# Channels by index in the head, three stores for each tile, and first expert rows loaded by GpSimd, in the third layer of a four-layer kernel

**Profiler page.** How to read it: one execution, slowest core, us unless ns; L and a number is a source line. 1 busy time by engine, 2 the same in 40 slices (tenths; PEclk the granted TensorE clock), 3 DMA queues, 4 the chain that set the end, 5 groups by cost and what they waited for, 6 DMA issues and landing times.

```text
span 867.1 us, 13078 instructions
## 1 busy us (share of the span) xinstructions
PE 736.5 (85%) x4450; PEld 450.7 (52%) x4451; DVE 433.3 (50%) x1105; ACT 321.9 (37%) x659; POOL 208.7 (24%) x246
## 2 busy tenths in 40 slices
PE   5999899896999999999999979449999887258882
PEld 2544676342444444545776536237677446157771
DVE  2677353454320203445787247136666647247763
ACT  4342334435442424124666554313233664111120
POOL 0275000775100000020000015302222115734441
PEclk9999999998999999999999989759999999669996
DMA  9994001151152401032560084845674101112224
GB/s 363 409 213 113 13 25 37 47 44 6 37 96 62 85 18 31 19 57 45 82 112 4 3 364 113 187 72 110 116 139 73 50 0 34 53 49 66 59 64 145
DMA packets 89157, 78.37 MB, mean 90 GB/s; under 512 B 8593, under 2 KB 85034, under 8 KB 88208
## 3 DMA queue, kind: packets, MB, share of 16 engines
q1 hardware_dynamic: 83504, 67.91, 32.0%
q0 software_dynamic: 5600, 9.77, 5.3%
HBM read 53.09 MB, written 26.12 MB: 91 GB/s over the span
## 4 chain that ended last, share of the span: by engine, by line
PE 66%; DVE 8%; DMA 7%; ACT 6%; issue 5%; SPq 4%; POOL 3%; DVEq 1%; POOLq 0%; ACTq 0%
PE ps L1584 13%; DMA work<-xg 5%; SPq L2213 4%; PE ps L872 3%; POOL xg L734 3%; PE ps L887 3%; PE ps L888 3%; PE ps L1237 2%; PE ps L1693 2%; PE ps L1228 2%; PE ps L984 2%; PE ps L998 2%; PE ps L986 2%; PE ps L542 2%; PE ps L184 2%
## 5 line engine op out<-in xcount | busy, mean ns | idle before, releaser
L1584 PE MATMUL ps<-work,wb 128*128 128x512 f32 x256 | 112.3, 592 | 0.0
L734 POOL DMA_INDIRECT xg<-work,slots x80 | 82.5, 1031 | 80.3 <-DVE work L658 35.8
L1584 PEld LDWEIGHTS ps<-work,wb 128*128 128x128 f32 x256 | 47.7, 190 | 55.9 <-issue 55.8
L2423 ACT ACTIVATE work<-ps,work 128x128 f32<-128x128 f32 x96 | 27.4, 368 | 92.5 <-PE ps L2307 92.5
L1809 ACT ACTIVATE work<-ps,cols 128x512 f32<-128x512 f32 x32 | 22.0, 686 | 94.3 <-PE ps L1584 94.3
L745 POOL DMA_INDIRECT work<-yg,slots x32 | 32.3, 1011 | 80.4 <-DMA yg<-work 71.0
L1213 POOL DMA_INDIRECT yg<-work x39 | 37.9, 971 | 48.0 <-DVE work L1286 37.3
L2285 POOL DMA_INDIRECT yg<-work,wb x24 | 23.4, 973 | 103.5 <-DVE work L2489 103.5
L2498 DVE TENSOR_TENSOR work<-ps,wb 128x512 f32<-128x512 f32 x64 | 42.0, 681 | 10.9 <-PE ps L2330 10.7
L1261 ACT ACTIVATE work<-ps 128x256 f32<-128x256 f32 x39 | 14.9, 383 | 85.1 <-PE ps L1228 85.1
L1844 ACT ACTIVATE work<-ps 128x1024 f32<-128x1024 f32 x32 | 32.7, 1022 | 34.5 <-PE ps L1668 34.4
(11 more groups left out here) (340 smaller groups left out, 1612.5 us busy)
## 6 DMA issues: line engine op xcount, KB each, us to landing
wa<-in_w SPq DMA_DIRECT2D x1, 7680.0 KB, 21.8
wa<-in_w SPq DMA_DIRECT2D x1, 6144.0 KB, 18.0
work<-parts_k SPq DMA_DIRECT2D x30, 192.0 KB
work<-parts_r SPq DMA_DIRECT2D x24, 192.0 KB
wa<-parts_q SPq DMA_DIRECT2D x18, 192.0 KB
wa<-parts_k SPq DMA_DIRECT2D x18, 192.0 KB
parts_k<-work SPq DMA_DIRECT2D x24, 128.0 KB, 2.5
wa<-yg SPq DMA_DIRECT2D x12, 256.0 KB, 4.0
```

The costliest lines, as they stand in the source:

```text
L734: eng.indirect_dma_start(xg[L], bass.IndirectOffsetOnAxis(ap=slots[:, k, t:t + 1], axis=0), rows, None, bounds_check=SLOTS[L] - 1, oob_is_ ...
L1584: mm = eng.matmul(bank(H_BANK[o]), tern[nm][:, k * 512 + o * P:k * 512 + (o + 1) * P], src[k], start=(k == 0), stop=(k == 3))
```

**Starting point.**

| what | value |
|---|---|
| time, median of 3 runs | 866.31 us (864.81 to 869.9) |
| the profiled execution, its own time | 869.04 us |
| its span | 867.1 us |
| TensorE busy | 736.5 us (85%) |
| VectorE busy | 433.3 us (50%) |
| ScalarE busy | 321.9 us (37%) |
| GpSimd busy | 208.7 us (24%) |
| mean granted clock of TensorE | 0.939 of full speed |
| DMA moved | 78.37 MB, mean 90 GB/s |

**Task.**

```python
xs = jnp.pad(x, ((0, 0), (1, 0), (0, 0)))[:, :-1]
xx = xs - x
xk = x + xx * time_maa_k          # xv, xr, xg alike
r = (xr @ w_r.T).reshape(Bs, Ts, H, N).transpose(0, 2, 1, 3)
k = (xk @ w_k.T).reshape(Bs, Ts, H, N).transpose(0, 2, 3, 1)
v = (xv @ w_v.T).reshape(Bs, Ts, H, N).transpose(0, 2, 1, 3)
g = jax.nn.silu(xg @ w_g.T)
w = jnp.exp(-jnp.exp(time_decay))
...
def step(state, inp):             # a scan over chunks of 32 tokens
    rr, kk, vv = inp
    y = rr @ kk * Wmat @ vv + rr @ state * wb
    state = ws * state + kk * wk @ vv
    return (state, y)
...
y = y * ln_g + ln_b               # after a norm within each head
return (y * g) @ w_o.T
```

**Patch.** The columns of r's and k's weights (and the decay's column for each channel) are permuted on the host, so that the 128 partitions hold the channels by index in the head first and by head second. The DRAM copies become `(part, 128, tokens)`, and one transfer stores two or three parts of a tile: three transfers for each tile instead of eight, with the same bytes. SyncE issues them when the last of their parts is made, and loads the first pack after the second tile's stores instead of after the fourth's. The first three tiles of expert rows are loaded by GpSimd, after its scatters have landed, with semaphores of their own (`begun2`); the later ones stay with SyncE. The two products that depend on the order of channels follow it: `kw` is indexed by (c h), and the mask of the state is a new table `same` with ones, with a plain product in place of a scaled one.

```diff
-        parts2 = {m: [work[:, 3072 * a + k * 1024:3072 * a + (k + 1) * 1024].bitcast(BF16) for k in range(3)]
-                  for a, m in enumerate("rk")}
+        parts2_all = {m: work[:, 3072 * a:3072 * (a + 1)].bitcast(BF16).rearrange("p (n t) -> p n t", n=3)
+                      for a, m in enumerate("rk")}
+        parts2 = {m: [parts2_all[m][:, n, :] for n in range(3)] for m in "rk"}
...
-        pd2 = {m: nc.dram_tensor(f"parts2_{m}", (n, HD, H, N), BF16, kind="Internal").ap()
+        pd2 = {m: nc.dram_tensor(f"parts2_{m}", (n, P, N), BF16, kind="Internal").ap()
                for m, n in (("r", 5), ("k", 3))}
...
+        begun2 = [sem(f"x2_begun{k}") for k in range(3)]
...
-            wk = wkt.rearrange("p (o h c) -> p o h c", o=1, c=1).broadcast_to([P, 4, H, HD])
+            wk = wkt.rearrange("p (o c h) -> p o c h", o=1, c=1).broadcast_to([P, 4, HD, H])
             for n in range(2):
                 eng.wait_ge(pe.sem, pe.at(f"t{n}"))
-                eng.tensor_tensor(kw[:, n * T:(n + 1) * T].rearrange("p (b h c) -> p b h c", h=H, c=HD),
-                                  bank(U2_BANK[f"t{n}"]).rearrange("p (b h c) -> p b h c", h=H, c=HD), wk, ALU.mult)\
+                eng.tensor_tensor(kw[:, n * T:(n + 1) * T].rearrange("p (b c h) -> p b c h", h=H, c=HD),
+                                  bank(U2_BANK[f"t{n}"]).rearrange("p (b c h) -> p b c h", h=H, c=HD), wk, ALU.mult)\
                    .then_inc(st.sem, 1)
-            same = tab("grp").rearrange("p (o c) -> p o c", o=1).broadcast_to([P, 4, P])
+            same = tab("same").rearrange("p (o c) -> p o c", o=1).broadcast_to([P, 4, P])
             for n in range(2):
                 eng.wait_ge(pe.sem, pe.at(f"s{n}"))
-                eng.scalar_tensor_tensor(out=s0_half[n].rearrange("p (b c) -> p b c", c=P),
-                                         in0=bank(U2_BANK[f"s{n}"]).rearrange("p (b c) -> p b c", c=P),
-                                         scalar=float(HD), in1=same, op0=ALU.mult, op1=ALU.mult).then_inc(st.sem, 1)
+                eng.tensor_tensor(s0_half[n].rearrange("p (b c) -> p b c", c=P),
+                                  bank(U2_BANK[f"s{n}"]).rearrange("p (b c) -> p b c", c=P), same, ALU.mult)\
+                   .then_inc(st.sem, 1)
...
             def out(m, n, at, i):
-                eng.dma_start(pd2[m][at].rearrange("d h t -> h d t")[:, :, i * T:(i + 1) * T],
-                              tile(parts2[m][n], i)).then_inc(parts2_out[i], 16)
+                ts = slice(i * T, (i + 1) * T)
+                eng.dma_start(pd2[m][at:at + n].rearrange("n c t -> c n t")[:, :, ts],
+                              parts2_all[m][:, 0:n, ts]).then_inc(parts2_out[i], 16)
 
             def pack(b):
                 for r in range(3):
                     rows = slice(r * 3 * HD, (r + 1) * 3 * HD)
                     for m, src in enumerate((pd2["r"][r:r + 3], pd2["k"][0:3])):
-                        eng.dma_start(pk2[b % 2][rows, m], src[:, :, :, b * SEQ:(b + 1) * SEQ]
-                                      .rearrange("j d h t -> (j d) h t")).then_inc(packed2[b % 2], 16)
+                        eng.dma_start(pk2[b % 2][rows, m], src[:, :, b * SEQ:(b + 1) * SEQ]
+                                      .rearrange("j (d h) t -> (j d) h t", h=H)).then_inc(packed2[b % 2], 16)
...
             for i in range(NT):
-                for m in "rk":
-                    eng.wait_ge(ac.sem, ac.at(f"1{m}{i}"))
-                    out(m, 0, 0, i)
-                    if m == "r":
-                        out(m, 0, 3, i)
-                for m in "rk":
-                    eng.wait_ge(ac.sem, ac.at(f"2{m}{i}"))
-                    out(m, 1, 1, i)
-                    if m == "r":
-                        out(m, 1, 4, i)
+                eng.wait_ge(ac.sem, ac.at(f"2r{i}"))
+                out("r", 2, 3, i)
                 for m in "rk":
                     eng.wait_ge(dv.sem, dv.at(f"3{m}{i}"))
-                    out(m, 2, 2, i)
-            eng.wait_ge(parts2_out[0], 16 * 8)
-            pack(0)
+                    out(m, 3, 0, i)
+                if i == 1:
+                    eng.wait_ge(parts2_out[0], 16 * 3)
+                    pack(0)
             for i in range(1, NT):
-                eng.wait_ge(parts2_out[i], 16 * 8)
+                eng.wait_ge(parts2_out[i], 16 * 3)
             pack(1)
-            eng.wait_ge(scattered[2], 16 * NTOK)
-            for m in range(3):
-                load(m)
...
             values(0)
+            eng.wait_ge(scattered[2], 16 * NTOK)
+            for k in range(3):
+                eng.dma_start(x_in[2][k], xg[2][k * P:(k + 1) * P, :]).then_inc(begun2[k], 16)
             values(1)
...
             def turn(m):
-                eng.wait_ge(loaded2[m % 3], 16 * (m // 3 + 1))
+                if m < 3:
+                    eng.wait_ge(begun2[m], 16)
+                else:
+                    eng.wait_ge(loaded2[m % 3], 16 * (m // 3))
...
             for i in range(NT):
-                eng.wait_ge(parts2_out[i], 16 * 8)
+                eng.wait_ge(parts2_out[i], 16 * 3)
...
     t["grp"] = (j // HD == q // HD) / HD
+    t["same"] = j % H == q // HD
...
+    by = _np.arange(P).reshape(H, HD).T.reshape(-1)
...
-         "r2": a["L2_attn_w_r"].T, "k2": a["L2_attn_w_k"].T, "v2": a["L2_attn_w_v"], "g2": a["L2_attn_w_g"].T,
+         "r2": a["L2_attn_w_r"].T[:, by], "k2": a["L2_attn_w_k"].T[:, by], "v2": a["L2_attn_w_v"], "g2": a["L2_attn_w_g"].T,
...
-         "td_ch": rows(_np.repeat(a["L2_attn_time_decay"], HD), 1), "ln_g": rows(a["L2_attn_ln_g"], 1),
+         "td_ch": rows(_np.tile(a["L2_attn_time_decay"], HD), 1), "ln_g": rows(a["L2_attn_ln_g"], 1),
```

More of the change, by code:

```diff
@@ L54 @@
         ("cosq_row", P), ("sinq_row", P), ("cosk_row", P), ("sink_row", P),
-        ("code", E), ("lag", P), ("before", P), ("iota_q", P), ("rev_j", 1), ("grp", P), ("token", 2 * NTOK),
+        ("code", E), ("lag", P), ("before", P), ("iota_q", P), ("rev_j", 1), ("grp", P), ("same", P), ("token", 2 * NTOK),
         ("keep_t", P), ("first_slot", E), ("tiles", MAX_TILES), ("places", MAX_TILES), ("starts", NTOK)]
```

**Estimate beforehand.** Transfers, no longer SyncE's issue, bound the start: 14.5 + 3.5 + 7.4 = 25.4 us, or 29 at share 0.86, from 531.68 to near 561. First transpose near 560 instead of 574.2, 14 us gained: 852.5 us, range 845.5 to 860.5.

**Outcome.** New time over old: 0.9869, so faster.

The changed kernel takes 855.38 us, median of 4 runs (855.05 to 856.54), against 866.53 us for the kernel before in the same comparison: a ratio of 0.9869, 95% interval 0.9838 to 0.9900, 11.2 us less. A second comparison, with more runs, gave 854.95 us against 869.83 us: 0.9819, interval 0.9802 to 0.9836, 14.9 us less. The profiled execution of the first comparison took 855.58 us, with a span of 853.5 us.

The account below looks back on a forecast made before the run.

Parts of the forecast that it names:

- What bounds the stage: Third layer before the first experts' rows: with twelve stores instead of thirty-two, SyncE's issue no longer limits; what is left is transfer time.
- When the rows land: First expert rows, loaded by GpSimd after its scatters: landed between 555 and 561 instead of 574.2.
- The estimate of 3 us for the scatters: After GpSimd's last scatter ends at 549.13: an estimated 3 us more until it has landed and the rows can load.
- the 8.27 of the upper bound: Load of the first expert rows: at most the 8.27 us it took to land in the kernel before.
- The sum of transfers: Before the first transpose: stores 14.5 us, scatters 3.5, first pack 7.4; 25.4 us, or 29 at a share of 0.86.
- The share of the packing stage before, 0.86: DMA share from 552 to 574.2 in the kernel before, used to stretch the transfers from 25.4 to 29 us.
- What arrives at the end: Loop after the start: second pack has over 20 us, a batch taking 25; the rest is serial, so the gain should carry.
- The time: Whole kernel: 852.5 us expected, range 845.5 to 860.5, from a first transpose 14 us earlier.
- The 0.92 for a faster kernel: Whole kernel: chance given to a faster result, beside 0.05 for the same and 0.03 for slower.
- The rival: Mixed stores, scatters and packing loads move at only 139 GB/s: 6.4 MB take 46 us, time 870 us; slower had 0.03.

**Why the prediction was nearly right.**

**The cause.** Before, the loop of the third layer could not start, because the first expert rows stood in SyncE's queue behind thirty-two stores and twelve packing loads: TensorE was busy for 1.0 us in 22.2. The change takes this wait from three sides, and all three are needed. Counted from the layer's first projection, the first transpose of expert rows came at 56.1 us before and at 38.6 after, and the layer ended 15.9 us earlier. With the rows' move to GpSimd alone it ended 7.8 us earlier, since the start then waited for the first pack; with everything but the rows' move 7.7, since TensorE waited 14.7 us for the rows; with the first pack put back behind all stores 10.9, as the rows, issued among the loads of both packs, then took 8.6 us to land instead of 2.6; with the eight small stores in the new order 8.2, as the stores and the fourth tile of rows came later and the clock fell behind that tile's wait.

**What bounds the stage** (forecast: SyncE's issue, then transfers): right. While the stores ran, the DMA share was 0.75 before at 207 GB/s, with SyncE issuing without a pause. After, it was 0.92 and 0.90 at 242 and 285 GB/s, and SyncE waited 7.4 us for a store to land.

**When the rows land** (forecast: between 555 and 561): right, near 558.2, when the first transpose's wait for them ended. Two terms missed in opposite ways. The estimate of 3 us for the scatters had no row behind it: GpSimd could issue the load 4.6 us after its last scatter's end, 4.1 of them spent waiting. The load took 2.6 us and not the 8.27 of the upper bound.

**The sum of transfers** (forecast: 25.4 us if the engines are full, 29 at a share of 0.86, the start near 560 and 14 us earlier): this term was sized too large. From the first store's issue at 533.11 to the last one's landing at 557.95 it took 24.8 us, and the start, counted from the layer's first projection, came 17.4 us earlier. The share of the packing stage before, 0.86, was the wrong one to carry over; with the issue out of the way the engines were 0.91 busy. Even that leaves about 22.7 us of full engines (24.8 at 0.91) and not 25.4, so the rates were set too low as well; which of them was not separated.

**What arrives at the end** (forecast: the second pack has over 20 us until it is needed, so the gain carries): here the step failed in part. The pack came in time, though it was needed sooner: 16.5 us after the start (14.4 in the kernel before), as one of the eight sequences takes about 13.5 us in the loop and not 25. But the fourth tile of expert rows stood behind the pack's six issues, and those behind the last store's landing at 557.95. It landed at 569.06, and its transpose came 10.9 us behind the first instead of 8.9; the loop became 1.6 us longer. With that one load ahead of the pack the distance was 9.3 us, yet the layer ended no earlier: the eighth tile then waited 1.80 us, and behind that wait the granted clock was 0.52 for 7.1 us, in which TensorE did what took 4.1 us at full clock.

**The time** (forecast: 852.5 us, range 845.5 to 860.5): 855.38 us, 11.2 us below the kernel before and not 13.8. A second comparison gave 14.9 us. The layer itself moved by 15.9 and 15.3 us in the two traces. The difference of the two comparisons lies mostly in the unchanged kernel and was not traced: its medians were 866.5, 870.8 and 869.8 us in three comparisons, and those of the changed one 855.4 and 855.0 in two. That the number came so near is in part luck: the start gained 3.4 us more than forecast, and the loop and what lies outside the layer took back 1.6 and 2.2 us. The 0.92 for a faster kernel holds in the sense that both intervals lie below 1; the forecast itself was a gain of only 1.6%.

**The rival** (forecast: mixed stores, scatters and packs at 139 GB/s, 870 us): it did not happen. That rate belongs to packing loads; in the stretches of the stores the engines moved 207 GB/s before and 242 and 285 after. But with the first pack put back behind all stores, so that SyncE's transfers beside the rows were packing loads, it was 133 GB/s at a share of 0.92, and the rows took 8.6 us to land.

The rows, on GpSimd's queue, came in while SyncE's transfers were still under way. Issued 5.6 us after the last 384 KB store, they took 2.6 us and landed within 0.3 us of it; issued just ahead of the packing loads, with only the rows moved, they took 3.4 us, and issued among the loads of both packs 8.6 us. That they did not have to stand behind all that SyncE had queued before them agrees with the Trainium skill, "DMA: Bandwidth & Descriptors", section "Queues, rings and completion order": each DMA engine takes turns, packet by packet, between the queues that have work for it.

**What to carry to other kernels.**

When a stage waits for a small transfer, look at what its issuing engine has in front of it, issue times included: here 21 us of store issues and 13 us of packing loads stood before 64.5 KB of rows. Before sizing the gain, find the chain that ends next: the rows' move alone met another wait and gave half, 7.8 us, the change without one of its parts gave 7.7 to 10.9, and the whole gave 15.9. And look for the second transfer in the same place: a tile behind the moved ones still waited where the first had waited. A wait inside the loop can cost more than its own length: here 1.80 us of waiting were followed by 3.0 us lost to a low clock.

**What was not expected of the hardware.**

SyncE's time to issue a transfer did not follow its bytes. Most 128 KB stores took 0.60 us in the kernel before. A 384 KB store of k took 0.36 us in the changed kernel at the stage's beginning, and about 1.0 us later (timeline of SyncE's queue):

```profile
535.59 0.36 SPq L2209 DMA_DIRECT2D parts_k<-work  x1
...
549.55 1.03 SPq L2209 DMA_DIRECT2D parts_k<-work  x1
```

The granted clock of TensorE did not gain from the shorter pause. Before the loop TensorE stood almost still for 23 us in the kernel before (1.0 us of work in it) and for 5.2 us in the changed one (0.6 us of work); the first 10 us of the loop had a mean granted clock of 0.65 and 0.59, between the two levels of 1.2 and 2.4 GHz, and the next 10 us the full 2.4 GHz in both (first the kernel before, then the changed one, columns as above):

```profile
574.25:584.25 10.00, 8.40 (x72) 6.29 (x72) 5.48 (x19) 2.28 (x8) 0.00 (x0) 0.65 0.08 21
584.25:594.25 10.00, 9.94 (x130) 7.74 (x123) 7.22 (x23) 3.37 (x13) 2.93 (x3) 1.00 0.42 87
558.23:568.23 10.00, 7.88 (x51) 5.94 (x51) 5.00 (x18) 2.29 (x8) 0.00 (x0) 0.59 0.78 130
568.23:578.23 10.00, 9.12 (x120) 6.83 (x121) 5.92 (x20) 1.66 (x7) 3.01 (x3) 1.00 0.29 68
```

Inside the loop the clock fell once more in two of the kernels, to about the lower level: to 0.53 for 7.3 us behind a wait of 1.65 us for a tile (eight stores in the new order), and to 0.52 for 7.1 us behind one of 1.80 us (one load ahead of the second pack). In the changed kernel the fourth tile's wait of 1.07 us was followed by 1.00. The two stretches cost 2.9 and 3.0 us against the same work in the changed kernel, more than the waits themselves. That the waits made the clock fall is read from the order alone; no run here varies it.
